# First feed-forward weights: two output tiles to a transfer, two buffers of a pair in place of four of one tile

## The edit

A load fetches two neighbouring output tiles, 1 MB, into one half of w1t. It waits until both tiles that used this half are done. Where four semaphores counted the loads of four buffers, two count those of two pairs; the matmuls and the size of w1t stay.

```diff
             def load_w1(f):
                 t_, a = HALVES[f // 32]
                 ot = a * 32 + f % 32
-                if f >= 4:
-                    sy.wait_ge(sem("t_f"), f - 3)
-                sy.dma_start(w1t[:, f % 4].rearrange("p a b -> p (a b)"),
-                             w1q[ot]).then_inc(sem(f"w1_ld{f % 4}"), 16)
+
+                k = f // 2
+                if k >= 2:
+                    sy.wait_ge(sem("t_f"), f - 2)
+                sy.dma_start(w1t[:, 2 * (k % 2):2 * (k % 2) + 2].rearrange("p s a b -> p s (a b)"),
+                             w1q[ot:ot + 2].rearrange("s p x -> p s x")).then_inc(sem(f"w1_ld{k % 2}"), 16)
...
-                if 40 <= n < 44:
+                if n in (40, 42):
                     load_w1(n - 40)
...
-                        if f >= 4:
+                        if f >= 4 and f % 2 == 0:
                             load_w1(f)
...
-                        t.wait_ge(sem(f"w1_ld{f % 4}"), 16 * (f // 4 + 1))
+                        t.wait_ge(sem(f"w1_ld{f // 2 % 2}"), 16 * (f // 4 + 1))
```

## The program it belongs to

```python
xn = _layernorm(x)
x = x + attn(xn, Wq, bq, Wk, bk, Wv, bv, Wo, bo) + ffn(xn, ln_w, ln_b, W1, b1, W2, b2)

def ffn(inputs, ln_w, ln_b, W1, b1, W2, b2):
    x = bf16_round(inputs)
    h = mx_layernorm(x, ln_w, ln_b)
    h = mx_linear(h, W1, b1)      # 2048 -> 8192, both operands quantized
    h = mx_gelu(h)
    h = mx_linear(h, W2, b2)      # 8192 -> 2048, both operands quantized
    return bf16_round(x + h)
```

## Baseline

| what | value |
|---|---|
| time, 3 runs: lowest, median, highest | 4505.58, 4841.3, 4888.83 us |
| profiled execution: time | 4488.6 us |
| profiled execution: span of its slowest core | 4487.1 us |
| TensorE busy | 4225.9 us (94%) |
| VectorE busy | 2585.6 us (58%) |
| ScalarE busy | 1726.8 us (38%) |
| output projection ends, first F1 pass begins | 2703.3 us into the span |

### Its profile

One profiled execution on the slowest core, in us unless ns is written; L12 is line 12 of the kernel. 1 busy time (PEld: TensorE's weight loads), 2 busy tenths in 40 slices (PEclk: granted clock), 3 DMA queues, 4 the chain that ended last, 5 costly groups with the idle time before them and its releaser, 6 DMA issues.

```text
span 4487.1 us, 70561 instructions; the slowest of 8 cores (4450.5 to 4487.1 us)
## 1 busy us (share of the span) xinstructions
PE 4225.9 (94%) x25792; PEld 2143.0 (48%) x25792; DVE 2585.6 (58%) x3152; ACT 1726.8 (38%) x1900; POOL 431.0 (10%) x547
## 2 busy tenths in 40 slices
PE   5987999699996999999999889999999999999998
PEld 3433444344344666666666334444444444444443
DVE  4466888587877787887886668864004400440040
ACT  4323112311116999999996003330033003300300
POOL 1121333021300000000000000001100110011010
PEclk9998999899998999999999999999999999999999
DMA  9634554656375444343344999767645765566564
GB/s 233 159 103 137 156 146 110 175 141 166 108 193 174 147 143 136 116 152 142 124 146 114 229 267 296 234 217 213 207 146 170 201 196 155 170 194 185 168 199 147
DMA packets 238685, 764.50 MB, mean 170 GB/s; under 512 B 55200, under 2 KB 104432, under 8 KB 193040
## 3 DMA queue, kind: packets, MB, share of 16 engines
q1 hardware_dynamic: 151936, 558.16, 39.2%
q0 software_dynamic: 34960, 142.83, 14.2%
q10 hardware_dynamic: 51456, 58.99, 4.1%
HBM read 635.94 MB, written 168.04 MB: 179 GB/s over the span
## 4 chain that ended last, share of the span: by engine, by line
PE 59%; ACT 18%; DMA 8%; DVE 8%; issue 4%; SPq 1%; ACTq 0%; DVEq 0%; another core or an unknown queue 0%; POOL 0%; POOLq 0%
PE psum L788 20%; PE psum L772 19%; ACT pt L888 17%; PE psum L659 10%; PE psum L656 4%; PE psum L740 3%; DVE qam L995 2%; DMA qin<-w1h 2%; DMA xtt<-xT 2%; PE psum L684 2%; DVE qin L1006 2%; DMA xb_a<-xs 1%; PE psum L700 1%; DMA xn_h<-xnb 1%; DMA w1t<-w1q 1%
## 5 line engine op out<-in xcount | busy, mean ns | idle before, releaser
L888 ACT ACTIVATE pt<-psum,cneg 128x1024 bf16<-128x1024 f32 x1024 | 1039.1, 1117 | 38.9 <-PE psum L684 36.2
L788 PE MATMUL psum<-g,w2t 128*128 128x512 bf16 x4096 | 884.7, 379 | 0.0
L788 PEld LDWEIGHTS psum<-g,w2t 128*128 128x128 bf16 x4096 | 400.8, 98 | 483.3
L914 ACT ACTIVATE g<-psum,b_s 128x512 bf16<-128x512 f32 x256 | 176.3, 690 | 837.5 <-PE psum L772 555.9
L995 DVE TENSOR_REDUCE qam<-qin 128x64 f32<-128x2048 f32 x128 | 469.3, 3666 | 37.8 <-DMA qin<-w1h 20.7
L772 PE MATMUL psum<-xlt_a,w1t 128*128 128x512 bf16 x2048 | 443.0, 379 | 1.7 <-DMA w1t<-w1q 1.6
L772 PE MATMUL psum<-xlt_b,w1t 128*128 128x512 bf16 x2048 | 442.8, 379 | 0.5 <-DMA w1t<-w1q 0.5
L1214 DVE TENSOR_TENSOR fo<-xft,h 128x512 bf16<-128x512 bf16 x64 | 27.2, 424 | 592.4 <-ACT h L933 592.4
L933 ACT ACTIVATE h<-psum,b_s 128x512 bf16<-128x512 f32 x64 | 44.1, 689 | 835.6 <-PE psum L788 835.6
L659 PE MATMUL psum<-xnt,w_a 128*128 128x512 bf16 x1536 | 336.3, 379 | 0.0
L700 PEld LDWEIGHTS psum<-vh_a,pt 128*128 128x128 bf16 x4096 | 275.4, 98 | 126.6 <-issue 10.6
(11 more groups left out here) (125 smaller groups left out, 4038.8 us busy)
## 6 DMA issues: line engine op xcount, KB each, us to landing
w1t<-w1q SPq DMA_DIRECT2D x256, 512.0 KB, 3.8
w2t<-w2q SPq DMA_DIRECT2D x128, 1024.0 KB, 6.2
qin<-w1h SPq DMA_DIRECT2D x64, 1024.0 KB, 9.5
qin<-w2h SPq DMA_DIRECT2D x34, 1024.0 KB, 6.8
w1q<-qout SPq DMA_DIRECT2D x64, 512.0 KB
qin<-w2h POOLq DMA_DIRECT2D x30, 1024.0 KB, 11.2
v_h<-stage ACTq DMA_DIRECT2D x32, 520.0 KB, 11.1
k_t<-stage ACTq DMA_DIRECT2D x32, 512.0 KB, 3.5
```

The lines of the kernel that those rows point to most:

```text
L788: mm = t.matmul(bk(RING[n % 8]), w2t[:, m % 4, k, :], gsl[GSLOT[(tb, a)]][:, k, :], start=(a == 0 and k == 0), stop=(a == 1 and k == 31))
L888: sc.activation(pt[:, gp % 6, :], psum[:, 2 * (gp % 2):2 * (gp % 2) + 2, :].rearrange("p a b -> p (a b)"), AF.Exp, bias=cneg[:, h:h + 1], ...
L914: sc.activation(g1[:, pr, f % 2, :], bk(RING[n % 8]), AF.Identity, bias=b1_s[:, ot:ot + 1]).then_inc(sem("s_e1"), 1)
```

## Expected

TensorE was taken to bound the first product's passes. Stalls of 42 us in the first pass and 8 us in the second, about 50 us or 1.1%, on 4505.58 us gave 4553 us, range 4500 to 4640.

## Timing with the edit

The edit cost 0.61% of the run time.

The ratio of the changed kernel's time to the time before is 1.0061 (95% interval 1.0039 to 1.0083): 0.6% slower; 0.0061 x 4505.58 us are 27 us (18 to 37). The medians of 11 runs each are 4681.18 and 4505.58 us; about half of the runs had one die or both at a lower granted clock, so the ratio and all that follows rest on the executions, and on the cores, without that. The profiled execution took 4529.92 us, with 4528.4 us on its slowest core, core 1, which was also the slowest in the profile of before: 41.3 us more than the 4487.1 us there. On that core TensorE now idles for the weights of the first product.

A forecast was written before the change was run, and what follows sets the result against it.

The forecast's parts named there:

- Nothing to win: Feed-forward's first product, eight passes: TensorE sets the time, so at best 1.7 us of idling on the weights goes.
- a stall of 3 us for each of about 14 pairs in the first pass: First pass, beside weight quantization: a 1 MB load takes 9.9 us against a lead of 6.94 us; 42 us in all.
- 0.5 us a pair for the transposing loads: Second pass: transposed loads follow on the same queue, costing some 0.5 us for each of 16 pairs, 8 us.
- Later passes add nothing: First product, passes after the second: no added stall was forecast.
- The way to the other side: First pass: a pair issued alone lands within 6.94 us, and the time stays at about 4505 us.

## Looking back

### Why the prediction was right in direction and cause, and which step of its sum failed

**The main cause is the lead.** In the ring before, a weight buffer came free three tiles, 10.4 us, ahead of its next use; with pairs it is two tiles, 6.94 us. Beside the quantization's transfers a 1 MB load takes 9.8 us in the median, and TensorE waits: 35.5 us on the slowest core, where it had been 2.1. That it is the lead, and not the size of the transfer, two kernels show. With the old transfers of 512 KB and a ring of three buffers in place of four, so that only the lead is 6.94 us, the kernel was as slow as with pairs, 1.0069 of the time before (1.0039 to 1.0098); its loads landed in 4.9 us in the median of the first pass, but in up to 10.8. With pairs and a third buffer, so that the lead is 13.9 us, it took 1.0003 (0.9975 to 1.0031), although its loads still landed in 7.3 to 9.0 us (the medians of its buffers).

**Nothing to win: right.** The prediction said that TensorE paces these passes and that only its 1.7 us of waiting could go (2.1 on that core, with the other half of the matmuls, which the prediction left out). Where the loads land in time, two passes take 221.01 us before and after alike. The gain of larger transfers was there and had no taker: once the quantization is over a pair lands in 4.8 us, where each load of 512 KB took 3.7 us. The Trainium skill, "DMA: Bandwidth & Descriptors", section "Rules for kernel authors", asks for at least 1 MiB per transfer for the best bandwidth and names coalescing as the cure for small ones. That these landings agree with it is beside the point here: the bytes came fast enough on average, and what was short was the time ahead.

**The step that failed: a stall of 3 us for each of about 14 pairs in the first pass, 42 us.** The landing was forecast at 9.9 us and measured at 9.8, and 11 of the 14 pairs did take longer than 6.94 us. But the step charged every late pair in full, as if none gained by the wait for the one ahead. A wait for one half of the ring comes while the load of the other half is already under way, and gives it that much more time: on the slowest core the pair issued at 2747.97 us took 12.1 us and cost nothing, since TensorE had waited 5.5 us for the pair ahead of it. Four of the late pairs, each directly behind one that was waited for, made no wait. So the first pass had seven waits, of 0.5 to 6.6 us: 23.7 us in place of 42, and some 17 us in the mean of the eight cores. With what the clock took (below), it lost 33.3 us on the slowest core.

**The second pass, 0.5 us a pair for the transposing loads, 8 us: near in size by luck, the cause wrong.** No row gave the 0.5 us. The pass lost 6.0 us, but all in three waits beside the five quantization chunks; the pairs before them, with a transposing load behind each, went without a wait. With the quantization moved out of the first two passes, core 1 ran 960 matmuls in a row while the transposing loads went on.

**"Later passes add nothing": wrong for the third.** It lost 8.6 us, 6.1 of them in four waits; quantization lasts through three passes, and the 50 us were a sum over two. The first of the waits, 0.96 us, came before GpSimd issued anything in that pass and stays unexplained. The second, 2.53 us, came beside the transfers of the last chunks. By the other two, 2.6 us, GpSimd had also begun to load for the second product (from 3048 us), and what delayed these pairs is not separated.

**A term that the prediction lacked: the clock.** After waits of 4.15, 5.54 and 6.61 us TensorE resumed at a granted clock of 0.50, for 3.4 to 5.1 us; it also fell to 0.50 after waits of 2.78 and 2.53 us, and not after one of 3.32. The matmuls of the first product took 897.6 us of busy time in place of 885.8, and 12.4 of the 47.9 us lost in the three passes are not waiting. The Trainium skill, "TensorE: Matmul & The Clock Gate", section "Part 1: The HAM clock gate", says that the clock has two states, 1.2 and 2.4 GHz, and that idleness brings the lower one; the stretches at 0.50 after these waits and 1.00 elsewhere agree, though here the length of a wait alone did not tell which it would be.

**The sum.** Forecast were about 50 us, 1.1%; the runs show 0.6%, 27 us (18 to 37). The profiled cores differ by 41.3 us: 47.9 lost now, against 2.8 lost before, less the 3.7 us by which the first product began sooner. That this is near to 50 is in part luck: the first pass was put too high, and the third pass and the clock, which were put at nothing, made up for some of it. The profile of before lies at the low end of its runs (4488.6 us, where the lowest is 4484.26), and the waits after differ from core to core, 17.8 to 36.6 us. So the runs show less than these two profiles; the direction, the place and the order of size stand.

**The way to the other side**, that a pair issued alone would land within 6.94 us even in the first pass, did not happen with the quantization beside it (9.8 us) and did happen without it (5.4 us). The weight loads are issued by SyncE and the quantization's transfers by GpSimd, and yet the one delays the other. The Trainium skill, "DMA: Bandwidth & Descriptors", section "Issuing engines are not separate DMA queues", says that transfers of all issuing engines run on the same 16 DMA engines; the two landing times agree.

**What the pair adds to the lead** is smaller and is not fully separated. With two transfers of 512 KB issued at the pair's release, so that the second tile of a pair has 10.4 us again, the waits were 16.4 us a core, against 28.2 with pairs and 4.2 before, on the same four cores. So joining the two transfers into one, with one completion, costs about half of the added waits, 11.8 of 24.0 us, where the release is by pairs; with every tile at 6.94 us, as in the ring of three, small transfers save little (24.8 against 29.4 us).

### What to carry to other kernels

Joining two loads in a ring of unchanged size shortens the lead: four buffers of a tile give three tiles of time, two buffers of a pair give two. Compare that lead with the longest landings of the busiest stretch, not with a median: the pairs' median over the whole run, 5.0 us, fitted into 6.94 us and the 9.8 us of the first pass did not; and with three buffers of 512 KB even the median of the first pass fitted, 4.9 us, while the longest landing was 10.8 us and the kernel lost as much. In the sum, do not charge every late load: a wait for one buffer is time given to the next. If larger transfers are wanted, give the ring one buffer more: with a third pair six of eight cores had no wait, though one still waited 8.8 us for a landing of over 20 us.

### What the runs showed that was not expected

A wait for data cost more than its length. With 35.5 us of waiting came 12.4 us at a lower rate of work, a third more, most of it since TensorE ran at half its clock after five of the fourteen waits. And in the kernel with a third pair the three passes beside the quantization ran without a gap on six of eight cores, 331.5 us, where even the kernel before lost 2.8 us on core 1; the ratio of 1.0003 shows no gain from it, since the interval (0.9975 to 1.0031) is wider than these few microseconds.
